# ScalarE normalises 18 raw tiles of the first step, the last sixteen roots are taken by VectorE, and the sigmoid table and two transposes move into the table phase

## The chip, the cores and the metric

The kernel runs on one core of one Trainium2 chip. The metric is the device time of one execution in microseconds (us). Engines: PE is TensorE, ACT is ScalarE, DVE is VectorE, POOL is GpSimd, SP is SyncE, which only issues transfers here.

## The reference

A graph layer on 6250 nodes with 128 features. Each node has 32 neighbours, whose normalised rows go through an LSTM in order; the last h is projected and added to x.

```python
h = jnp.maximum(_layernorm(x, axis=-1), 0.0)
deg = edge_index.shape[1] // n                  # 200000 // 6250 = 32
seq = h[edge_index[1]].reshape(n, deg, d)       # d = 128
def step(carry, x_t):
    h, c = carry
    gates = x_t @ w_ih.T + h @ w_hh.T + (b_ih + b_hh)
    i, f, g, o = jnp.split(gates, 4, axis=-1)
    c = sigmoid(f) * c + sigmoid(i) * jnp.tanh(g)
    h = sigmoid(o) * jnp.tanh(c)
# 32 steps from h = c = 0
return x + (h_last @ w_lin.T + b_lin)
```

The layer norm is (x - mean) / sqrt(var + 1e-5). Everything is float32.

## The kernel before

The nodes lie in 48 tiles of 128 and a tail of 106. Twelve groups of four tiles and the tail group are the thirteen units of a step; the tail stands seventh. Two steps form a pass, sixteen passes the run; the first and the last are unrolled, the others are a loop. Each engine has its own program in a fixed order, tied by semaphores.

*Table phase.* relu(layernorm(x)) @ w_ih.T is computed once per node and stored in device memory (`gate_table`, 512 numbers a row), tile by tile. VectorE takes statistics (L706, L714), makes a scale and a shift per row and normalises the tile (`norm_tile`, L747). TensorE transposes it (`transpose_tile`, L418), ScalarE applies the relu (`relu_tile`, L601), TensorE multiplies (`table_tile`, L424), ScalarE copies the row block out of PSUM (`copy_tile`, L606), SP stores it (L289). VectorE's work is written as numbered slots, one tile of x each; `STARTS` says at which slot the statistics of a chunk begin and how many tiles a slot takes. The root of the variance is taken for whole sets of tiles (`SETS`): `ask_roots` adds eps, ScalarE takes the square root (`take_roots`, L612), `take_scales` makes 1/root with one Newton step on VectorE.

*First step.* Since the table is not ready, GpSimd gathers raw rows of x for the first step (L365), 48 tiles that lie in slots 5 to 7 of the eight gather buffers (`first_x`). They need the same normalisation: VectorE takes their statistics and normalises them in place (`norm_first`, L753), part of them during the table phase, the rest between the first step's units. Their last 24 form the last set; its roots are asked for in unit r = 2 and ScalarE takes them there (`LAST_ASKED`). TensorE transposes four tiles of a group (`transpose_first`, L458) two units ahead, behind the products of unit r (`first_products`, L469 to L475); VectorE applies the relu (`relu_first`, L829).

*A unit* of any step: ScalarE applies tanh to the candidate (L633) and sigmoid to the gates (L627), VectorE forms input * candidate (`input_part_of`, L863 in the first step, L865 later), ScalarE takes tanh of the cell (L662), VectorE multiplies to h (`new_h`, L894). h is split in a rounded part (ScalarE, L666) and a low part (VectorE, `low_h`, L899).

*Later steps.* GpSimd gathers four table tiles per unit (L400) into one of eight buffers; TensorE transposes them into PSUM (L530) and adds the three products with the split h and the split weights (L542 to L544). GpSimd may fill slots 5, 6 and 7 for the first time only when the raw rows in them are transposed:

```python
elif slot >= FIRST_SLOT:
    pool.wait_ge(first_transposed, BIG // (SLOTS - FIRST_SLOT) * (slot - FIRST_SLOT + 1))
```

and a slot again when `rows_used` shows that TensorE has read it (L394). The first gather waits until the whole table is stored (L371).

## Time and profile before

| | us |
|---|---|
| three timed runs, median (lowest, highest) | 1983.31 (1981.4, 1984.21) |
| profiled execution | 1980.9 |
| its span, first to last instruction | 1979.1 |
| PE busy, share of the span | 1887.1, 95% |
| DVE busy | 1362.2, 69% |
| ACT busy | 1422.4, 72% |
| POOL busy | 1455.4, 74% |

Busy shares are means over a table phase of some 65 us, a first step of some 62 and 31 further steps of some 60. A matmul's busy time contains waiting in its pipeline, and the issue of a gather on POOL is not counted as busy.

### The profile page before, as it was taken

The page shows a single profiled execution, that of the slowest core. Times are in us where ns is not written, and L with a number is a line of the kernel's source. Part 1 is how long each engine was busy: PE and PEld are TensorE (multiplying, and loading weights), DVE is VectorE, ACT ScalarE, POOL GpSimd, SP SyncE. Part 2 cuts the span into 40 slices and gives each one's busy share as a digit, 9 for nine tenths or more (in the row PEclk, how much of TensorE's full clock was granted, in tenths as well). Part 3 has the DMA queues.
Part 4 walks back from the last instruction along what each step waited for, and adds up shares of the span by engine and source line. Part 5 has one row for each costly group of instructions (what it writes and reads, how often), then busy time and mean ns, then how long its engine had stood idle before and what let it go on. Part 6 is the DMA issues. An engine that isn't in the chain of part 4 may idle for free.

```text
span 1979.1 us, 41226 instructions
## 1 busy us (share of the span) xinstructions
PE 1887.1 (95%) x11166; PEld 1543.0 (78%) x11166; DVE 1362.2 (69%) x2388; ACT 1422.4 (72%) x2549; POOL 1455.4 (74%) x1543
## 2 busy tenths in 40 slices
PE   8789999999999999999999999999999999999998
PEld 3357788888888888777777787777887778887787
DVE  8667667776777676666666666666666666666665
ACT  6666777777777777777777777777777777777775
POOL 6746777777777777777777777777777777777774
PEclk9999999999999999999999999999999999999999
DMA  9746777777777777777777777777777777777776
GB/s 292 239 119 195 213 216 215 215 213 215 214 215 215 214 214 214 214 214 215 214 215 214 214 214 214 214 215 214 214 215 214 214 214 213 215 215 213 215 224 179
DMA packets 152408, 422.13 MB, mean 213 GB/s; under 512 B 33684, under 2 KB 46408, under 8 KB 152288
## 3 DMA queue, kind: packets, MB, share of 16 engines
q0 software_dynamic: 120656, 393.58, 67.2%
q1 hardware_dynamic: 31482, 27.17, 4.4%
q14 instruction: 104, 0.85, 0.1%
q10 hardware_dynamic: 150, 0.27, 0.1%
q8 instruction: 16, 0.26, 0.1%
HBM read 404.84 MB, written 16.06 MB: 213 GB/s over the span
## 4 chain that ended last, share of the span: by engine, by line
POOL 50%; issue 21%; DVE 12%; PE 8%; ACT 7%; DMA 1%; POOLq 1%; DVEq 0%; ACTq 0%; SPq 0%
POOL rows L400 50%; DVE cell L880 3%; ACT cell L633 3%; ACT ps L627 3%; DVE h_lo L899 3%; DVE input_part L865 3%; PE ps L424 2%; PE ps L530 2%; PE ps L542 1%; PE ps L543 1%; PE ps L544 1%; DVE ps L873 1%; ACT tanh_c L662 1%; PE ps L469 1%; PE ps L484 0%
## 5 line engine op out<-in xcount | busy, mean ns | idle before, releaser
L400 POOL DMA_INDIRECT rows<-gate_table,step_idx x1488 | 1407.9, 946 | 480.7 <-issue 446.8
L530 PE MATMUL ps<-ident,rows 128*128 128x128 f32 x5952 | 790.1, 274 | 52.6 <-DMA rows<-gate_table,step_idx 37.9
L530 PEld LDWEIGHTS ps<-ident,rows 128*128 128x128 f32 x5952 | 683.2, 141 | 199.7 <-issue 85.1
L627 ACT ACTIVATE ps<-ps,bias_cols 128x512 f32<-128x512 f32 (+1 forms) x1235 | 758.8, 636 | 56.0 <-PE ps L544 45.3
L542 PE MATMUL ps<-h_hi,w_hh_hi 128*128 128x512 f32 x1488 | 653.8, 439 | 0.0
L543 PE MATMUL ps<-h_lo,w_hh_hi 128*128 128x512 f32 x1488 | 589.0, 396 | 0.0
L544 PE MATMUL ps<-h_hi,w_hh_lo 128*128 128x512 f32 x1488 | 586.4, 394 | 0.0
L662 ACT ACTIVATE tanh_c<-cell 128x512 f32<-128x512 f32 (+1 forms) x416 | 252.0, 606 | 429.9 <-DVE cell L880 429.6
L894 DVE TENSOR_TENSOR ps<-ps,tanh_c 128x512 f32<-128x512 f32 x372 | 260.0, 699 | 276.9 <-ACT tanh_c L662 276.9
L873 DVE TENSOR_TENSOR ps<-ps,cell 128x512 f32<-128x512 f32 (+1 forms) x403 | 268.4, 666 | 197.6 <-ACT ps L627 197.6
L544 PEld LDWEIGHTS ps<-h_hi,w_hh_lo 128*128 128x128 f32 x1488 | 280.0, 188 | 69.1
L542 PEld LDWEIGHTS ps<-h_hi,w_hh_hi 128*128 128x128 f32 x1488 | 281.5, 189 | 35.0
L543 PEld LDWEIGHTS ps<-h_lo,w_hh_hi 128*128 128x128 f32 x1488 | 283.0, 190 | 32.8
L880 DVE TENSOR_TENSOR cell<-ps,input_part 128x512 f32<-128x512 f32 (+1 forms) x403 | 265.7, 659 | 42.5 <-DVE input_part L865 0.5
L633 ACT ACTIVATE cell<-ps,bias_cols 128x512 f32<-128x512 f32 (+1 forms) x416 | 269.2, 647 | 29.0 <-PE ps L469 14.3
L865 DVE TENSOR_TENSOR input_part<-ps,cell 128x512 f32<-128x512 f32 (+1 forms) x403 | 262.3, 651 | 34.1 <-ACT ps L627 33.2
L899 DVE TENSOR_TENSOR h_lo<-ps,h_hi 128x512 fp32r<-128x512 f32 x372 | 253.3, 681 | 14.9 <-ACT h_hi L666 14.9
L666 ACT ACTIVATE h_hi<-ps 128x512 fp32r<-128x512 f32 x372 | 221.8, 596 | 9.7 <-DVE ps L894 9.4
L365 POOL DMA_INDIRECT rows<-x,step_idx x48 | 45.9, 956 | 19.1 <-issue 14.0
L424 PE MATMUL ps<-w_ih_sb,feat 128*128 128x512 f32 (+1 forms) x98 | 50.6, 621 | 0.4 <-issue 0.3
L538 PE MATMUL ps<-h_tail,w_hh_sb 128*128 128x106 f32 x248 | 37.7, 275 | 0.0
L606 ACT ACTIVATE rows<-ps 128x512 f32<-128x512 f32 (+1 forms) x49 | 29.3, 597 | 9.6 <-DMA gate_table<-rows 7.0
(56 smaller groups left out, 365.8 us busy)
## 6 DMA issues: line engine op xcount, KB each, us to landing
tail_rows<-gate_table SPq DMA_DIRECT2D x3286, 2.0 KB
rows<-gate_table,step_idx POOLq DMA_INDIRECT x1488, 3.7
gate_table<-rows SPq DMA_DIRECT2D x49, 256.0 KB
out<-x_sb SPq DMA_DIRECT2D x12, 256.0 KB
x_sb<-x SPq DMA_DIRECT2D x3, 768.0 KB, 9.0
step_idx<-steps SPq DMA_DIRECT2D x32, 24.5 KB, 3.1
rows<-x,step_idx POOLq DMA_INDIRECT x48, 3.5
x_sb<-x SPq DMA_DIRECT2D x1, 512.0 KB, 5.3
```

The costliest lines, as they stand in the source:

```text
L400: pool.indirect_dma_start(rows[:, slot, j, :], None, table, bass.IndirectOffsetOnAxis(ap=step_idx[:, s, g * TPG + j:g * TPG + j + 1].bitca ...
L530: last = nc.tensor.matmul(ps[:, base + q, j * P:j * P + m], src[:, q * hid:(q + 1) * hid], ident[0:m, 0:m], start=(j == 0), stop=first_ste ...
L542: nc.tensor.matmul(acc, hi, h_hi[:, g, 0:n], start=False, stop=False, skip_group_check=True)
L543: nc.tensor.matmul(acc, hi, h_lo[:, g, 0:n], start=False, stop=False, skip_group_check=True)
L544: return nc.tensor.matmul(acc, lo, h_hi[:, g, 0:n], start=False, stop=True, skip_group_check=True)
L627: return nc.scalar.activation(bank, bank, ACT.Sigmoid, bias=bias_cols[:, q:q + 1])
L633: nc.scalar.activation(cell[:, GROUPS + k % 2, 0:n], ps[:, 4 * (k % 2) + CAND, 0:n], ACT.Tanh, bias=bias_cols[:, CAND:CAND + 1]).then_inc( ...
L662: nc.scalar.activation(tanh_c[:, k % 2, 0:n], cell[:, g, 0:n], ACT.Tanh).then_inc(tanh_c_ready, 1)
L865: product = nc.vector.tensor_tensor(input_part[:, buf, 0:n], gate, cand, ALU.mult)
L873: nc.vector.tensor_tensor(gate, gate, cell[:, g, 0:n], ALU.mult).then_inc(forget_part_done, 1)
L880: nc.vector.tensor_tensor(cell[:, g, 0:n], ps[:, 4 * buf + FORGET, 0:n], input_part[:, buf, 0:n], ALU.add).then_inc(cell_ready, 1)
L899: nc.vector.tensor_tensor(h_lo[:, g, :], ps[:, 4 * (k % 2) + OUTPUT, :], h_hi[:, g, :].bitcast(F32), ALU.subtract).then_inc(h_lo_ready, 1)
```

## The change

*Sets and slots.* The last set of raw tiles is 32 to 47 (sixteen) instead of 24 to 47, and VectorE's statistics of tiles 12 to 39 are put into earlier slots of the table phase; the loop has 49 slots instead of 53. Statistics of the last eight tiles stay in the first step, in units r = 0 and r = 2.

*Normalisation.* `ACT_TILES` lists 18 raw tiles that ScalarE normalises (`norm_first_act`, Identity with a scale and a bias): tiles 20 to 27 in the table phase and every odd tile from 29 on. Groups 7 to 11 are normalised in units r = 1, 5, 6, 7, 8 (`LATE_UNITS`), two tiles on each engine. VectorE's part now stands between the relu and the cell product of the next unit, ScalarE's between the candidate's tanh and the input's sigmoid.

*Roots.* For the last set VectorE guesses 1/root from the exponent bits and takes three Newton steps, in units r = 3 and r = 4; ScalarE takes no square root in the first step.

*Tables and transposes.* ScalarE runs a one-column sigmoid at tile 43 of the table phase, behind its last square root. The transposes of groups 0 and 1 stand before the last four tiles of the table phase, group 1 in another PSUM bank. The split of w_hh moves from the first step to slot 35.

```diff
-        SLOT_COUNT = 53
+        SLOT_COUNT = 49
+        ACT_NORMS = {40: [20], 41: [21], 44: [22], 45: [23], 47: [24], 48: [25, 26, 27]}
+        LATE_GROUP = 7
+        ACT_TILES = [f for tiles in ACT_NORMS.values() for f in tiles] + [
+            f for f in range(LATE_GROUP * TPG, full_tiles) if f % 2]
+        LATE_UNITS = {1: 7, 5: 8, 6: 9, 7: 10, 8: 11}
+        WARM_TILE = 43
+        SPLIT_SLOT = 35
...
+        def first_bank(r):
+            return INPUT if r == 1 else 4 * (first_units[r] % 2) + FORGET
...
+            def transpose_first(r):
+                by_act = sum(f < TPG * (r + 1) for f in ACT_TILES)
+                pe.wait_ge(first_normed, TPG * (r + 1) - by_act)
+                wait_from_one(pe, first_normed_act, by_act)
...
+            transpose_first(0)
+            transpose_first(1)
             four_tiles(full_tiles // 4 - 1)
             table_tile(full_tiles, 0, tail)
...
-                pe.wait_ge(first_feat_ready, r + 1)
+                pe.wait_ge(first_feat_ready, max(r + 1, 2))
...
+                if r == 1:
+                    pe.wait_ge(table_row_ready, n_tiles)
...
-            transpose_first(0)
-            transpose_first(1)
             passes(pe, gate_sums)
...
+            def norm_first_act(f):
+                col = first_col[f]
+                act.wait_ge(scales_ready, set_of["first", f] + 1)
+                nc.scalar.activation(first_x(f), first_x(f), ACT.Identity, bias=shift[:, col:col + 1],
+                                     scale=scale[:, col:col + 1]).then_inc(first_normed_act, 1)
...
+                if t == WARM_TILE:
+                    act.wait_ge(bias_copied, 1)
+                    nc.scalar.activation(warm[:, :], bias_cols[:, 0:1], ACT.Sigmoid)
+                for f in ACT_NORMS.get(t, []):
+                    norm_first_act(f)
...
+                    if raw in LATE_UNITS:
+                        r = LATE_UNITS[raw]
+                        for f in range(TPG * r, TPG * (r + 1)):
+                            if f in ACT_TILES:
+                                norm_first_act(f)
                     if early:
                         activate_input(*following)
...
-                    if raw_unit(i, k) and k == LAST_ASKED:
-                        take_roots(len(SETS) - 1)
...
+                if slot == SPLIT_SLOT:
+                    split_weights()
+                if slot >= SLOT_COUNT - 2:
+                    relu_first(slot - SLOT_COUNT + 2)
...
+            def better_root(step, out):
+                nc.vector.tensor_tensor(newton[:, cols], inv_root[:, cols], inv_root[:, cols], ALU.mult
+                                        ).then_inc(root_step, 1)
...
+            def guess_last_roots():
+                ask_roots(LAST)
+                dve.wait_ge(root_step, ROOT_OPS * LAST + 1)
+                nc.vector.tensor_scalar(inv_root[:, last_cols].bitcast(I32), var_eps[:, last_cols].bitcast(I32),
+                                        -0.5, ROOT_GUESS, ALU.mult, ALU.add).then_inc(root_step, 1)
+                better_root(2, inv_root)
...
+            def late_first_rows(r):
+                if r == 0:
+                    last_stats(BIG - 2)
+                if r == 2:
+                    last_stats(BIG - 1)
+                if r == 3:
+                    guess_last_roots()
+                if r == 4:
+                    take_last_scales()
+                if r in LATE_UNITS:
+                    g = LATE_UNITS[r]
+                    for f in range(TPG * g, TPG * (g + 1)):
+                        if f not in ACT_TILES:
+                            norm_first(f)
...
-                    if raw is not None and raw + 2 < BIG:
-                        relu_first(raw + 2)
+                    if raw is not None:
+                        if raw + 2 < BIG:
+                            relu_first(raw + 2)
+                        late_first_rows(raw)
                     if following and sched.first_step(*following):
                         input_part_of(*following)
...
-                    if raw is not None:
-                        last_first_rows(raw)
-                        known = known_first if raw <= LAST_ASKED else full_tiles
-                        for f in range(normed_first, min(known, TPG * (raw + 4))):
-                            norm_first(f)
-                            normed_first += 1
-                    if first_pass and k == TAIL_AT:
-                        split_weights()
```

How the instructions stand on the engines at three places follows; a row is a line of the kernel, the operation, what it writes and reads, its size, and a count of equal neighbours.

ScalarE at the end of the table phase and the start of the first step, before (L601 is the relu of a tile, L606 the copy of a table row block, L633 and L627 the first unit's tanh and sigmoids, L662 the tanh of its cell):

```order
L601 ACTIVATE feat<-ps 128x128
L606 ACTIVATE rows<-ps 128x512
L601 ACTIVATE feat<-ps 128x106
L606 ACTIVATE rows<-ps 128x512 x2
L606 ACTIVATE rows<-ps 106x512
L633 ACT_TABLE_LOAD
L633 ACTIVATE cell<-ps,bias_cols 128x512
L627 ACT_TABLE_LOAD
L627 ACTIVATE ps<-ps,bias_cols 128x512 x2
L662 ACTIVATE tanh_c<-cell 128x512
```

and now, first around tile 43 (L631 is the last square root, L652 the one-column sigmoid, L636 a normalisation), then the end:

```order
L631 ACTIVATE root<-var_eps 128x8
L620 ACTIVATE feat<-ps 128x128
L625 ACTIVATE rows<-ps 128x512
L652 ACT_TABLE_LOAD
L652 ACTIVATE warm<-bias_cols 128x1
L620 ACTIVATE feat<-ps 128x128
L625 ACTIVATE rows<-ps 128x512
L636 ACTIVATE rows<-rows,shift,scale 128x128
```

```order
L620 ACTIVATE feat<-ps 128x106
L625 ACTIVATE rows<-ps 128x512
L636 ACTIVATE rows<-rows,shift,scale 128x128
L625 ACTIVATE rows<-ps 128x512
L636 ACTIVATE rows<-rows,shift,scale 128x128 x3
L625 ACTIVATE rows<-ps 106x512
L665 ACTIVATE cell<-ps,bias_cols 128x512
L659 ACTIVATE ps<-ps,bias_cols 128x512 x2
L694 ACTIVATE tanh_c<-cell 128x512
```

One table load stands before the last tiles instead of two behind them, and normalisations stand between the copies.

TensorE at the end of the table phase, before (L418 transposes a tile of x, L424 is its product, L458 the raw transposes, L469 to L475 the first unit's products):

```order
L418 MATMUL ps<-ident,normed 128x128
L424 MATMUL ps<-w_ih_sb,feat 128x512
L418 MATMUL ps<-ident,normed 128x106
L424 MATMUL ps<-w_ih_sb,feat 128x512
L424 MATMUL ps<-w_ih_sb,feat 106x512
L458 MATMUL ps<-ident,rows 128x128 x8
L469 MATMUL ps<-first_feat,w_ih_sb 128x512
L472 MATMUL ps<-first_feat,w_ih_sb 128x512
```

and now (L471 the raw transposes, L435 and L441 the tile's transpose and product, L490 the first unit's first product):

```order
L471 MATMUL ps<-ident,rows 128x128 x8
L435 MATMUL ps<-ident,normed 128x128
L441 MATMUL ps<-w_ih_sb,feat 128x512
L435 MATMUL ps<-ident,normed 128x128
L441 MATMUL ps<-w_ih_sb,feat 128x512
L435 MATMUL ps<-ident,normed 128x128
L441 MATMUL ps<-w_ih_sb,feat 128x512
L435 MATMUL ps<-ident,normed 128x106
L441 MATMUL ps<-w_ih_sb,feat 128x512
L441 MATMUL ps<-w_ih_sb,feat 106x512
L490 MATMUL ps<-first_feat,w_ih_sb 128x512
```

The eight raw transposes moved ahead of the last four tiles, and the first product follows the table's last one directly.

VectorE in the first step around the roots, before (L719 adds eps, L894 is h, L829 the relu, L863 the cell product, L899 the low part of h, L726 to L739 the scales, L753 the normalisation):

```order
L719 TENSOR_SCALAR var_eps<-moments 128x24
L894 TENSOR_TENSOR ps<-ps,tanh_c 128x512
L829 TENSOR_SCALAR first_feat<-ps 128x512
L863 TENSOR_TENSOR cell<-ps,cell 128x512
L899 TENSOR_TENSOR h_lo<-ps,h_hi 128x512
L726 RECIPROCAL inv_root<-root 128x24
L728 TENSOR_TENSOR newton<-inv_root 128x24
L731 SCALAR_TENSOR_TENSOR newton<-newton,var_eps 128x24
L735 SCALAR_TENSOR_TENSOR scale<-newton,inv_root 128x24
L739 SCALAR_TENSOR_TENSOR shift<-moments,scale 128x24
L753 TENSOR_SCALAR rows<-rows,scale,shift 128x128 x4
L894 TENSOR_TENSOR ps<-ps,tanh_c 128x512
```

and now, in units r = 3 and r = 6 (L976 is h, L826 the relu, L755 adds eps, L911 the guess, L896 to L903 a Newton step, L945 the cell product, L981 the low part of h, L789 the normalisation):

```order
L976 TENSOR_TENSOR ps<-ps,tanh_c 128x512
L826 TENSOR_SCALAR first_feat<-ps 128x512
L755 TENSOR_SCALAR var_eps<-moments 128x16
L911 TENSOR_SCALAR inv_root<-var_eps 128x16
L896 TENSOR_TENSOR newton<-inv_root 128x16
L899 SCALAR_TENSOR_TENSOR newton<-newton,var_eps 128x16
L903 SCALAR_TENSOR_TENSOR inv_root<-newton,inv_root 128x16
L945 TENSOR_TENSOR cell<-ps,cell 128x512
L981 TENSOR_TENSOR h_lo<-ps,h_hi 128x512
```

```order
L976 TENSOR_TENSOR ps<-ps,tanh_c 128x512
L826 TENSOR_SCALAR first_feat<-ps 128x512
L789 TENSOR_SCALAR rows<-rows,scale,shift 128x128 x2
L945 TENSOR_TENSOR cell<-ps,cell 128x512
L981 TENSOR_TENSOR h_lo<-ps,h_hi 128x512
```

The extra work of a unit stands ahead of the cell product instead of behind the low part of h, and it is two normalisations instead of four.

## Rows read from the trace of the kernel before

**Rows 1.** The page: chain that ended last, and GpSimd's costliest group.
```profile
POOL 50%; issue 21%; DVE 12%; PE 8%; ACT 7%; DMA 1%; POOLq 1%; DVEq 0%; ACTq 0%; SPq 0%
...
L400 POOL DMA_INDIRECT rows<-gate_table,step_idx x1488 | 1407.9, 946 | 480.7 <-issue 446.8
```

**Rows 2.** Waits on GpSimd: waiting line, waited for, us in total, times, longest.
```profile
POOL rows L400 <- issue: 446.8, 1464, 0.7
...
POOL rows L400 <- PE ps L530: 16.0, 23, 5.3
```

**Rows 3.** Timeline, GpSimd: start, duration, line, operation, count, idle before it.
```profile
67.56 0.94 POOL L385 DMA_INDIRECT tail_rows<-gate_table,step_idx  x1 [1.09 <-DMA gate_table<-rows]
...
121.32 0.94 POOL L400 DMA_INDIRECT rows<-gate_table,step_idx  x1 [17.82 <-PE ps L458]
...
131.32 0.94 POOL L400 DMA_INDIRECT rows<-gate_table,step_idx  x1 [5.30 <-PE ps L530]
...
165.51 0.96 POOL L400 DMA_INDIRECT rows<-gate_table,step_idx  x1 [4.31 <-PE ps L530]
```

**Rows 4.** Timeline from the end of the table phase to the third unit.
```profile
63.51 0.60 ACT L606 ACTIVATE rows<-ps 106x512 f32<-106x512 f32 x1 [0.66 <-DMA gate_table<-rows]
...
64.72 1.02 PE L469 MATMUL ps<-first_feat,w_ih_sb 128*128 128x512 f32 x2
...
65.82 1.28 ACT L633 ACT_TABLE_LOAD   x1 [1.71 <-PE ps L469]
...
67.73 1.02 PE L469 MATMUL ps<-first_feat,w_ih_sb 128*128 128x512 f32 x2
67.82 1.28 ACT L627 ACT_TABLE_LOAD   x1
...
69.12 1.24 ACT L627 ACTIVATE ps<-ps,bias_cols 128x512 f32<-128x512 f32 x2
...
69.81 0.69 DVE L863 TENSOR_TENSOR cell<-ps,cell 128x512 f32<-128x512 f32 x1 [4.20 <-ACT ps L627]
...
72.54 1.13 PE L469 MATMUL ps<-first_feat,w_ih_sb 128*128 128x512 f32 x2 [1.63 <-DVE first_feat L829]
```

**Rows 5.** Timeline, the first step's last unit and the second step's first load.
```profile
124.62 1.02 PE L469 MATMUL ps<-first_feat,w_ih_sb 128*128 128x512 f32 x2
...
126.77 0.14 PEld L530 LDWEIGHTS ps<-ident,rows 128*128 128x128 f32 x1 [0.24 <-issue]
```

**Rows 6.** Waits on TensorE: raw transposes for normalised rows.
```profile
PE ps L458 <- DVE rows L753: 16.1, 5, 7.2
```

**Rows 7.** Timeline, VectorE's scales and normalisation in the first step; a short sigmoid.
```profile
87.02 0.29 DVE L726 RECIPROCAL inv_root<-root 128x24 f32<-128x24 f32 x1
...
88.26 1.11 DVE L753 TENSOR_SCALAR rows<-rows,scale,shift 128x128 f32<-128x128 f32 x4
...
98.47 0.31 ACT L627 ACTIVATE ps<-ps,bias_cols 128x106 f32<-128x106 f32 x1
```

**Rows 8.** Timeline of one unit of the first step.
```profile
74.66 0.67 DVE L894 TENSOR_TENSOR ps<-ps,tanh_c 128x512 f32<-128x512 f32 x1
...
75.24 0.68 DVE L829 TENSOR_SCALAR first_feat<-ps 128x512 f32<-128x512 f32 x1
...
75.83 0.68 DVE L863 TENSOR_TENSOR cell<-ps,cell 128x512 f32<-128x512 f32 x1
...
76.60 0.63 ACT L662 ACTIVATE tanh_c<-cell 128x512 f32<-128x512 f32 x1
...
77.03 0.86 DVE L706 BATCH_NORM_STATS2 stats<-rows 128x6 f32<-128x128 f32 x4
...
78.09 0.67 DVE L894 TENSOR_TENSOR ps<-ps,tanh_c 128x512 f32<-128x512 f32 x1
```

**Rows 9.** Stretches: us, TensorE busy (instructions), granted clock, DMA share, GB/s.
```profile
60.00:80.00 20.00, 16.73 (x56) 1.00 0.68 220
160.00:162.00 2.00, 2.00 (x8) 0.50 0.64 219
```

More of the change, by code:

```diff
@@ L16 @@
 TAIL_IDX_SLOT = 24
-LAST_ASKED = 2
 LOADED = 16
@@ L22 @@
 ROOT_OPS = 5
+ROOT_GUESS = 0x5F3759DF
 ROOT_SLOTS = 4
@@ L786, in _, with relu_first, split_weights @@
             nc.vector.tensor_copy(b_lin_all[:, :], ps[:, 1, 0:dim]).then_inc(bias_copied, 1)
-            normed_first = known_first = 0
+            def relu_first(r):
+                dve.wait_ge(first_transposed, r + 1)
+                nc.vector.tensor_scalar(first_feat[:, r % 2, :], ps[:, first_bank(r), :], 0.0, None, ALU.max
+                                        ).then_inc(first_feat_ready, 1)
+            def split_weights():
+                dve.wait_ge(weights_loaded, 32)
+                nc.vector.tensor_copy(w_hh_hi[:, :], w_hh_sb[:, :]).then_inc(w_split, 1)
+                dve.wait_ge(w_split, 1)
+                nc.vector.tensor_tensor(w_hh_lo[:, :], w_hh_sb[:, :], w_hh_hi[:, :].bitcast(F32), ALU.subtract
+                                        ).then_inc(w_split, 1)
+            early_norms = [f for f in range(LATE_GROUP * TPG) if f not in ACT_TILES]
             for slot in range(SLOT_COUNT):
@@ L807, in _ @@
                         take_scales(c)
-                        known_first += sum(u1 - u0 for s, u0, u1 in SETS[c] if s == "first")
+                        scaled = c
                 if not begun:
-                    for f in range(normed_first, min(known_first, normed_first + 2)):
-                        norm_first(f)
-                        normed_first += 1
+                    for f in early_norms[:2]:
+                        if set_of["first", f] <= scaled:
+                            norm_first(early_norms.pop(0))
+                if slot == SPLIT_SLOT:
+                    split_weights()
+                if slot >= SLOT_COUNT - 2:
+                    relu_first(slot - SLOT_COUNT + 2)
                 if slot == TAIL_IDX_SLOT:
@@ L816, in _ @@
                                             ).then_inc(tail_idx_scaled, 1)
+            assert not early_norms, early_norms
             def add_b_lin(g):
@@ L850, in split_weights, with last_stats @@
-            def split_weights():
-                dve.wait_ge(weights_loaded, 32)
-                nc.vector.tensor_copy(w_hh_hi[:, :], w_hh_sb[:, :]).then_inc(w_split, 1)
-                dve.wait_ge(w_split, 1)
-                nc.vector.tensor_tensor(w_hh_lo[:, :], w_hh_sb[:, :], w_hh_hi[:, :].bitcast(F32), ALU.subtract
-                                        ).then_inc(w_split, 1)
+            LAST = len(SETS) - 1
+            last_cols = set_cols[LAST]
+            def last_stats(r):
+                here = range(TPG * r, TPG * (r + 1))
+                dve.wait_ge(first_landed[r], 16 * TPG)
+                for u in here:
+                    row_stats("first", u)
+                for u in here:
+                    row_moments("first", u)
@@ new lines, in better_root @@
+            def better_root(step, out):
+                cols = last_cols
+                dve.wait_ge(root_step, ROOT_OPS * LAST + step)
+                nc.vector.tensor_tensor(newton[:, cols], inv_root[:, cols], inv_root[:, cols], ALU.mult
+                                        ).then_inc(root_step, 1)
+                dve.wait_ge(root_step, ROOT_OPS * LAST + step + 1)
+                nc.vector.scalar_tensor_tensor(out=newton[:, cols], in0=newton[:, cols], scalar=-0.5,
+                                               in1=var_eps[:, cols], op0=ALU.mult, op1=ALU.mult
+                                               ).then_inc(root_step, 1)
+                dve.wait_ge(root_step, ROOT_OPS * LAST + step + 2)
+                nc.vector.scalar_tensor_tensor(out=out[:, cols], in0=newton[:, cols], scalar=1.5,
+                                               in1=inv_root[:, cols], op0=ALU.add, op1=ALU.mult
+                                               ).then_inc(root_step, 1)
```

60 lines of the change are left out of this document (21 added, 39 removed).

## The prediction

> **What bounds the kernel now.** I read the chain of waits first. Half of it is GpSimd, and 21% more is "issue", time in which an engine waits for nothing that the profile shows; among the costliest groups GpSimd has one large one, the gathers of table rows (L400), 0.946 us each [rows 1]. The list of waits on GpSimd says why: of 1488 gathers 1464 waited for nothing but their own issue, 446.8 us in all, 0.305 each, so a gather comes every 1.25 us [rows 2]. A step has 48 of them, 60 us, and 31 steps make 1860 of the 1979 us. So the matmuls' 95% busy share misleads: the end is set by a gather queue that cannot go faster and whose length the change leaves alone. What can be gained is the time in which that queue stands still.
>
> The timeline of GpSimd shows where that is [rows 3]. Its first gather from the table starts at 67.56, when the table is stored. Then it stands three times: 17.82 before 121.32 (it waits until the raw rows of the first step's last group are transposed, L458, since they lie in the slot to be filled), 5.30 before 131.32 (until the first unit of the second step has used its rows, L530), and 4.31 before 165.51 (the same, behind the second step's tail). Less the usual 0.30 each that is 17.52 + 5.00 + 4.01 = 26.53 us. The other 21 waits for L530 hold little beyond their issue gap (16.0 in all less 5.3 and 4.3). All three are waits for TensorE, so the question is how much earlier TensorE gets through the first step.
>
> Next the first step itself. TensorE begins its products at 64.72 and comes to the second step at 126.77 [rows 4, 5]: 62 us for twelve units. The list of waits on TensorE has 16.1 us for normalised raw rows there, five waits, the longest 7.2 [rows 6].
>
> **The change, part by part.**
>
> *Table phase.* The eight raw transposes go ahead of the last four tiles. Four of them and three products make a unit of 3.01 us (64.72 to 67.73 [rows 4]); I give the eight 1.0 us, an estimate. ScalarE gets eight normalisations, one table load (1.28) and a one-column sigmoid (I allow 0.2). The trace has no such normalisation; the nearest rows are a sigmoid with a bias on 106 columns, 0.31 [rows 7], and a copy of 512 columns, 0.60 [rows 4]. 128 columns are close to the first: I take 0.33, so 8 x 0.33 + 1.28 + 0.2 = 4.1 us. Much lies beside other work: the load sits where TensorE does the raw transposes, and the copies wait for stores anyway (0.66 before the last one). I take the last copy, and with it GpSimd's start, 1.0 us later than now; the bounds are 0 and 4.1. Behind each ScalarE normalisation a relu or copy of the table is queued; the last four wait for scales that VectorE should have ready some 3 us before (an estimate from its slots). VectorE gets the weight split and more statistics in slots where it now waits for TensorE; I cost that at nothing, and at up to 2 us if its lead of four tiles is used up.
>
> The Trainium skill, "ScalarE: Activation LUTs", section "What ACT_TABLE_LOAD costs", adds a drain of some 1.38 us to each load, 2.66 in all. The trace shows 1.28 at 65.82 and nothing of a drain behind it (the load at 67.82 ends at 69.10, the sigmoid starts at 69.12 [rows 4]). By the page GpSimd would start 1.4 later. The same section gives about 0.09 us for each per-partition scale or bias, so about 0.48 for a normalisation by ScalarE; that would add 1.2 us over the four units below. By both the time would be 1964.9.
>
> *Start of the first step.* ScalarE now waits 1.71 us for the first product, loads the tanh table (1.28), then the sigmoid table (1.28) [rows 4]. Both loads go, since the one in the table phase serves both functions, and the products are ready when the last copy ends, at about 65.1. Tanh 0.69, sigmoid 0.65, so the first cell product starts at about 66.4 instead of 69.81: 3.4 earlier. The products of the third unit go from 72.54 to 69.15, the first h (1.4 behind the cell product) to 67.8.
>
> *The units.* A unit's loop through VectorE and ScalarE is read from 74.66 on [rows 8]: h to relu 0.58, relu to the cell product 0.59, that product 0.68, tanh 0.09 + 0.63, and 0.05 to the next h: 2.62. Four statistics now stand behind the low part of h and end the unit at 78.09; they cost 1.06 (78.09 - 77.03). The change puts its extra work between relu and cell product, so all of it adds:
> r0 and r2, statistics: 2.62 + 1.06 = 3.68 each.
> r3, five small operations, r4, seven. Five such took 1.24 (87.02 to 88.26 [rows 7]), 0.25 each: 3.86 and 4.36. The guess from exponent bits is no row of the trace; I take it for one of these.
> r1, r6, r7, r8, two normalisations on each engine. VectorE 2.62 + 2 x 0.26 (a quarter of four, 1.11 [rows 7]) = 3.1; ScalarE five activations that follow at 0.58 (two took 1.24 [rows 4]) + 0.66 = 3.5. ScalarE decides: 3.5. At 0.60 a normalisation it would be 4.0.
> r5 the same, with the tail unit behind it: 3.1 + 1.9, the latter an estimate, two thirds of 2.62 for its 106 columns: 5.0.
> Sum from the first h to the tenth: 2 x 3.68 + 3.86 + 4.36 + 4 x 3.5 + 5.0 = 34.6, so 67.8 + 34.6 = 102.4. The last relu ends 1.25 later, at 103.65; from the last unit's first product to the second step it is 126.77 - 124.62 = 2.15 [rows 5]: 105.8. TensorE comes to the second step D = 126.77 - 105.8 = 21.0 us earlier.
>
> The 7.2 us wait goes because no square root is taken in this step, the four others because a group is normalised one unit before its transposes stand in TensorE's queue. What is late next is VectorE's chain of new h, relu, extra work, cell product. In the new waits (scales by VectorE's root, ScalarE's share of a group) the next unit's input sigmoid is queued behind the normalisations on ScalarE, and the cell product on VectorE. Nothing on the DMA queues is moved; SP loads the next step's indices earlier, long before GpSimd asks for them.
>
> *What of D reaches the end.* GpSimd without its first two waits, and 1.0 later at the start, would come to the second of them at 131.32 - 22.52 + 1.0 = 109.8. The rows it waits for are free at 131.32 - 21.0 = 110.3. So the 17.52 is gone and 4.5 of the 5.0, and from there GpSimd runs 21.0 earlier, as TensorE does; at the third wait both are 21.0 earlier and GpSimd stands its 4.0 again. Saved: 21.0 us, TensorE's gain and no more. The profiled execution takes 1980.9 (span 1979.1 and 1.8 around it): 1959.9. It lies 2.4 below the median shown, 1983.3; from that median I predict **1962.3 us**.
>
> **The rivals.**
>
> *GpSimd never stands still.* In the second step TensorE works at half clock around the third wait: granted 0.50 between 160 and 162 [rows 9]. Some 5 us of it cost 2.5 (an estimate). If that fall does not come again, or the first step is faster than I think, the third wait shrinks until the gathers are one row from start to end: at most 26.5 - 1.0 = 25.5 saved, 1957.8. For it: the fall follows an idle stretch whose place shifts with the start. Against: the same sequence of units leads to it.
>
> *The late groups still hold TensorE.* Four groups are normalised only just in time (by my sum TensorE asks for the tenth group within 0.1 us of its end). If each of the four waits remains (16.1 - 7.2 = 8.9 us [rows 6]), 12 are saved: 1971. For it: the idle then also brings the lower clock, as now. Against: with a unit of lead a late group costs its lateness, not the whole loop.
>
> *Slower: the first step at 1.2 GHz.* TensorE's granted clock falls to 0.50 in stretches, as above. A unit of TensorE takes 3.01 at full clock (64.72 to 67.73 [rows 4]), 6.0 at half. If the clock stayed low from the table's end on, twelve units and the tail would take 74 us, and the second step begin 11 us later than now: 1994. It decides from 8 of 12 units on: 8 x 6.0 + 4 x 3.5 + 1.9 = 64, against 62 now. Against it: the clock is full from 60 to 80, through the table's end and the first units [rows 9], and what follows is the 7.2 us wait, which goes. The Trainium skill, "TensorE: Matmul & The Clock Gate", section "Part 1: The HAM clock gate", says that the throttled clock is the default and activity releases it; the full clock of the busy stretch from 60 to 80 agrees.
>
> *No change.* GpSimd's three waits do not shrink, because something other than the first step frees the slots. The releasers named are TensorE's lines, so I give it little: 1983.
>
> **How the numbers follow.** Forecast 0.47 (alone 1960 to 1965), gathers without a gap 0.27, late groups 0.18, no change 0.04, slower 0.04. A change of under 0.2%, 4 us, cannot be told from none. Faster is the first three, 0.92; same 0.04; slower 0.04. The range: the lower end is the full 26.5, 1956.8, the upper one 13 saved, 1970, which takes in the bounds of GpSimd's start (4.1), of the normalisations (4.0 for a unit: 2.0) and part of the late groups.
>
> **What would show it.** In the new profile: no table load after the table phase; no wait of 7 us for normalised rows; the second step from about 106 on; the first wait of GpSimd gone, the second under 1 us, the third about 4. A first step of over 50 us, or a start of the table's gathers after 72, would make the prediction wrong, and so would gathers further apart than 1.25 us.

## The result, and the profile after

The changed kernel takes 1961.2 us (median of 4 runs, 1960.16 to 1962.38) and the kernel before, timed beside it, 1982.36 (1980.98 to 1984.21). The ratio is 0.9893, with a 95% interval from 0.9876 to 0.991, so the change gains about 21 us. The forecast was 1962.3, in a range from 1956.8 to 1970. The profiled execution took 1960.5, with a span of 1958.7 against 1979.1.

The page of the changed kernel, the chain and GpSimd's costliest group, answers to [rows 1]:

```profile
POOL 47%; issue 21%; DVE 14%; ACT 10%; PE 5%; DMA 1%; SPq 1%; POOLq 1%; DVEq 0%; ACTq 0%
...
L417 POOL DMA_INDIRECT rows<-gate_table,step_idx x1488 | 1409.5, 947 | 457.8 <-issue 447.6
```

The bound is still the same queue of 1488 gathers. The idle time ahead of them fell from 480.7 to 457.8, by 22.9. The table's gathers start 0.6 later and the gathers are 1.6 longer in all (1409.5 against 1407.9), which leaves 20.7; the span fell by 20.4.

The timeline of GpSimd in the changed kernel (start, duration, line, operation, count, idle before it), the places where it stands longer than usual, answers to [rows 3]:

```profile
68.17 0.95 POOL L402 DMA_INDIRECT tail_rows<-gate_table,step_idx  x1 [2.12 <-DMA gate_table<-rows]
...
109.60 0.94 POOL L417 DMA_INDIRECT rows<-gate_table,step_idx  x1 [0.45 <-issue]
...
141.88 0.95 POOL L417 DMA_INDIRECT rows<-gate_table,step_idx  x1 [2.41 <-PE ps L551]
...
203.74 0.95 POOL L417 DMA_INDIRECT rows<-gate_table,step_idx  x1 [1.67 <-PE ps L551]
```

The wait of 17.82 is gone and the one of 5.30 is 0.45. The third, 4.31 before, is 2.41, and there is a fourth of 1.67, which before had none.

The timeline of the changed kernel from the table load to the third unit answers to [rows 4]:

```profile
57.41 1.28 ACT L652 ACT_TABLE_LOAD   x1
58.70 0.20 ACT L652 ACTIVATE warm<-bias_cols 128x1 f32<-128x1 f32 x1
...
59.45 0.49 ACT L636 ACTIVATE rows<-rows,shift,scale 128x128 f32<-128x128 f32 x1
...
64.12 0.64 ACT L625 ACTIVATE rows<-ps 106x512 f32<-106x512 f32 x1
64.60 0.74 ACT L665 ACTIVATE cell<-ps,bias_cols 128x512 f32<-128x512 f32 x1
...
65.92 0.69 DVE L945 TENSOR_TENSOR cell<-ps,cell 128x512 f32<-128x512 f32 x1 [3.45 <-ACT ps L659]
...
69.04 1.02 PE L490 MATMUL ps<-first_feat,w_ih_sb 128*128 128x512 f32 x2
```

The load at 57.41 is the last one. The tanh follows the last copy (64.12) at once, and the first cell product starts at 65.92 instead of 69.81. Of the Trainium skill's drain behind a load ("ScalarE: Activation LUTs", section "What ACT_TABLE_LOAD costs") nothing shows here either: 57.41 + 1.28 = 58.69, and the next activation starts at 58.70.

The waits on TensorE (waiting line, waited for, us in total, times, longest) and its first weight load of the second step answer to [rows 6] and [rows 5]:

```profile
PE ps L471 <- DVE rows L789: 0.8, 2, 0.5
```

```profile
105.05 0.14 PEld L551 LDWEIGHTS ps<-ident,rows 128*128 128x128 f32 x1 [0.24 <-issue]
```

Five waits of 16.1 became two of 0.8, and TensorE comes to the second step at 105.05, 21.7 earlier than the 126.77 of before. Of this, 3.9 lies ahead of the first cell product (69.81 and 65.92) and 17.8 behind it (from that product to the second step it was 56.96 and is 39.13).

TensorE's clock over its first step differs too. The first row is of the kernel before (us, TensorE busy with instructions, granted clock, DMA share, GB/s), the second of the changed kernel (the same, with PEld, DVE, ACT and POOL behind TensorE):

```profile
60.00:126.77 66.77, 47.36 (x128) 0.87 0.52 161
```

```profile
60.00:105.00 45.00, 40.55 (x123) 18.26 (x122) 36.10 (x93) 40.65 (x83) 32.73 (x35) 1.00 0.71 214
```

Two of the new units on VectorE and ScalarE in the changed kernel, r = 3 with five small operations and a late one with two normalisations on each engine:

```profile
78.10 0.70 DVE L976 TENSOR_TENSOR ps<-ps,tanh_c 128x512 f32<-128x512 f32 x1 [0.16 <-ACT tanh_c L694]
...
79.30 0.16 DVE L755 TENSOR_SCALAR var_eps<-moments 128x16 f32<-128x16 f32 x1
79.50 0.17 DVE L911 TENSOR_SCALAR inv_root<-var_eps 128x16 int32<-128x16 int32 x1
...
80.23 0.68 DVE L945 TENSOR_TENSOR cell<-ps,cell 128x512 f32<-128x512 f32 x1
...
81.66 0.70 DVE L976 TENSOR_TENSOR ps<-ps,tanh_c 128x512 f32<-128x512 f32 x1 [0.16 <-ACT tanh_c L694]
```

```profile
94.24 0.70 ACT L665 ACTIVATE cell<-ps,bias_cols 128x512 f32<-128x512 f32 x1
94.81 0.89 ACT L636 ACTIVATE rows<-rows,shift,scale 128x128 f32<-128x128 f32 x2
95.58 0.67 ACT L659 ACTIVATE ps<-ps,bias_cols 128x512 f32<-128x512 f32 x1
96.15 0.61 ACT L698 ACTIVATE h_hi<-ps 128x512 fp32r<-128x512 f32 x1
96.63 0.69 ACT L659 ACTIVATE ps<-ps,bias_cols 128x512 f32<-128x512 f32 x1
97.20 0.66 ACT L694 ACTIVATE tanh_c<-cell 128x512 f32<-128x512 f32 x1
97.81 0.69 ACT L665 ACTIVATE cell<-ps,bias_cols 128x512 f32<-128x512 f32 x1
```

The five small operations take 0.93 in all (79.30 to 80.23), 0.19 each, not 0.25. In the late unit ScalarE has next to no gap: from tanh to tanh it is 97.81 - 94.24 = 3.57, of which a pair of normalisations holds 0.77.

### The profile page after: what moved, and what is told of

Same layout as the page of the kernel before. It is cut to its first block, busy times and chain, and to the rows that moved or that the text cites. A ratio compares the mean times of both kernels' runs of the same rounds, so it can differ in the third digit from the quotient of the medians.

```text
span 1958.7 us, 41238 instructions
## 1 busy us (share of the span) xinstructions
PE 1877.7 (96%) x11166; PEld 1536.7 (78%) x11166; DVE 1360.5 (69%) x2382; ACT 1424.3 (73%) x2565; POOL 1457.0 (74%) x1543
## 4 chain that ended last, share of the span: by engine, by line
POOL 47%; issue 21%; DVE 14%; ACT 10%; PE 5%; DMA 1%; SPq 1%; POOLq 1%; DVEq 0%; ACTq 0%
POOL rows L417 47%; DVE cell L962 4%; ACT cell L665 4%; DVE input_part L947 4%; ACT ps L659 4%; DVE h_lo L981 4%; PE ps L551 1%; PE ps L441 1%; DMA gate_table<-rows 1%; ACT tanh_c L694 1%; DVE ps L955 1%; PE ps L563 1%; PE ps L565 1%; PE ps L564 1%; DVE ps L976 1%
## 5 line engine op out<-in xcount | busy, mean ns | idle before, releaser
L417 POOL DMA_INDIRECT rows<-gate_table,step_idx x1488 | 1409.5, 947 | 457.8 <-issue 447.6
L976 DVE TENSOR_TENSOR ps<-ps,tanh_c 128x512 f32<-128x512 f32 x372 | 260.3, 700 | 276.8 <-ACT tanh_c L694 276.7
L981 DVE TENSOR_TENSOR h_lo<-ps,h_hi 128x512 fp32r<-128x512 f32 x372 | 253.5, 681 | 14.7 <-ACT h_hi L698 14.7
L441 PE MATMUL ps<-w_ih_sb,feat 128*128 128x512 f32 (+1 forms) x98 | 51.0, 626 | 0.2 <-ACT feat L620 0.2
```

Source lines behind the costliest of these rows:

```text
L417: pool.indirect_dma_start(rows[:, slot, j, :], None, table, bass.IndirectOffsetOnAxis(ap=step_idx[:, s, g * TPG + j:g * TPG + j + 1].bitca ...
L976: nc.vector.tensor_tensor(dst, gate, tanh_c[:, buf, 0:n], ALU.mult).then_inc(h_computed, 1)
L981: nc.vector.tensor_tensor(h_lo[:, g, :], ps[:, 4 * (k % 2) + OUTPUT, :], h_hi[:, g, :].bitcast(F32), ALU.subtract).then_inc(h_lo_ready, 1)
```

## The experiments

Each kernel was timed beside the kernel before. That had medians of 1980.4 (beside the repeat, the run without the table load, the one with the roots by ScalarE and the first one with b_lin moved), 1981.0 (beside the last three) and 1980.3 (beside the other four). "Second step" is the start of TensorE's first weight load there; waits of GpSimd are given whole, with the usual 0.30. The edits are against the changed kernel, and differences are to its repeat, unless another is named.

A profile's span can be taken apart: the start of GpSimd's first table gather, the idle time ahead of its 1488 gathers, the time of the gathers themselves, and some 23 us more (22.8 to 23.9 in all profiles here). An edit on TensorE's way can act on the first two; the third changed by up to 5 us between profiles (1407.2 to 1412.5) with no edit to account for it. Where medians and waits disagree, the idle time is the better witness.

**The changed kernel again** (no edit).

> The changed kernel once more, as the reference for the runs beside it. Expected 1961 (1960 to 1963). In its profile the granted clock around 135 to 142 us tells whether the half clock of the kernel before was left out by chance (then it comes and goes between profiles, and GpSimd's third wait is 2 or 4 us) or for good.

Measured: 1960.11 (1959.47 to 1960.91), ratio 0.9901 [0.9886, 0.9917]; second step 105.17; waits 0.49, 2.91, 1.12. The waits repeat but not their sizes. This is TensorE's clock by stretches (us, then busy us of PE, PEld, DVE, ACT and POOL with instructions, granted clock, DMA share, GB/s), first in the profile of the result, then in this one:

```profile
136.00:138.00 2.00, 1.20 (x12) 0.96 (x11) 1.44 (x3) 0.36 (x1) 1.70 (x2) 1.00 0.68 176
138.00:140.00 2.00, 2.00 (x13) 1.53 (x11) 1.21 (x3) 1.69 (x6) 1.17 (x2) 1.00 0.73 217
```

```profile
136.00:138.00 2.00, 1.41 (x11) 1.01 (x10) 1.57 (x3) 0.23 (x2) 1.70 (x2) 0.65 0.67 197
138.00:140.00 2.00, 2.00 (x8) 1.71 (x8) 1.08 (x3) 1.69 (x6) 1.29 (x2) 0.50 0.71 201
```

The same kernel ran these stretches once at 2.4 GHz (granted 1.00) and once partly at 1.2 (0.50). The half clock goes with a third wait 0.5 longer and a fourth 0.55 shorter, and the idle time ahead of the gathers is the same (457.8 and 457.5), so it moved the idle time and cost nothing that shows.

**No table load in the table phase.** The sigmoid table is loaded where it is first used again.

```diff
-        WARM_TILE = 43
+        WARM_TILE = None
```

> The one-column sigmoid at tile 43 is left out, so the tanh and the sigmoid table are loaded behind the table phase again. Theory (the end follows TensorE's way through the first step): the first tanh waits for both loads, 2 x 1.28, the last copies come up to 1.5 earlier than with the warm load, the second step begins 1.5 to 2.5 later, and the time is 1.5 to 2.5 us above the changed kernel. Rival (the loads lie beside other work, and GpSimd's gather queue has slack): second step no more than 0.5 later, same time within 0.5.

Measured: 1961.54 (1960.88 to 1962.22), ratio 0.9907 [0.9892, 0.9923]; second step 108.39, 3.2 later than in the repeat; waits 3.64, 2.59, 1.75. The two loads stand in the path again:

```profile
65.00 1.28 ACT L665 ACT_TABLE_LOAD   x1
66.30 0.69 ACT L665 ACTIVATE cell<-ps,bias_cols 128x512 f32<-128x512 f32 x1
67.00 1.28 ACT L659 ACT_TABLE_LOAD   x1
```

Two loads and the gaps beside them are 2.6, and the last copy did not come earlier for the missing load, as I had expected, but at 64.40 instead of 64.12. So the first cell product starts 2.9 later (68.99, in the repeat 66.05), and the second step 3.2 later, more than expected. The median rose by 1.4 only, but GpSimd's idle time rose by the full delay, 461.1 against 457.5, so the theory's path to the end holds. The gathers of this profile took 1.0 less in all, and two medians of the changed kernel itself differ by 1.1 (1961.2 and 1960.1).

**The last roots by ScalarE**, one unit later than before, in place of the guess and its refinement on VectorE.

```diff
+                    if raw == 3:
+                        take_roots(len(SETS) - 1)
...
                 if r == 3:
-                    guess_last_roots()
+                    ask_roots(LAST)
                 if r == 4:
-                    take_last_scales()
+                    take_scales(LAST)
```

> The last sixteen roots are taken by ScalarE's square root again, asked for in unit r = 3 and used in r = 4; VectorE does 6 small operations instead of 12. Theory: two table loads and the root, 2.8 us, stand in ScalarE's chain of r = 3, VectorE saves 1.2; second step 1.5 to 2.5 later, time 1.5 to 2.5 above the changed kernel. Rival (the wait of 7.2 us of the kernel before was the price of the root's trip itself): 5 to 7 us later and TensorE falls to half clock behind the wait, time 6 or more above.

Measured: 1963.62 (1961.63 to 1964.81), ratio 0.992 [0.9904, 0.9935]; second step 107.79, 2.6 later; waits 2.38, 2.54, 1.95. ScalarE loads twice, at 79.99 and 81.52, 1.28 each, and VectorE stands 3.13 for the tanh. The small operations that stand there in the changed kernel take some 0.2 each. So the delay is near the theory's, and the rival's 5 to 7 did not come. The time is 3.5 above the repeat, more than the theory's 2.5; the table's first gather also came 0.7 later, at 69.00, where the edit doesn't reach. TensorE's waits for normalised rows (L471) are as small as without the square root:

```profile
PE ps L471 <- DVE rows L791: 1.0, 3, 0.4
```

**All late normalisations by VectorE**, ScalarE's share only in the table phase.

```diff
-        ACT_TILES = [f for tiles in ACT_NORMS.values() for f in tiles] + [
-            f for f in range(LATE_GROUP * TPG, full_tiles) if f % 2]
+        ACT_TILES = [f for tiles in ACT_NORMS.values() for f in tiles]
```

> ScalarE keeps its eight normalisations of the table phase; in the units r = 1, 5, 6, 7, 8 VectorE normalises all four tiles. Theory (a ScalarE normalisation took 0.48 us, the pair 0.87, so ScalarE already sets those units at 3.5 to 3.7; VectorE with 2.62 + 4 x 0.26 = 3.66 would set them as long): second step within 0.8 of the changed kernel's 105.1, time 0 to 1 above it. Rival (sharing the group between the engines is what shortens the units): 5 x 0.52 = 2.6 later, time 2 to 2.6 above.

Measured: 1961.19 (1960.11 to 1961.99), ratio 0.99 [0.9884, 0.9915]; second step 108.01, 2.8 later; waits 2.36, 2.60, 1.70. The delay is larger than the theory's 0.8. But 0.9 of it lies ahead of the first cell product (66.95, in the repeat 66.05), which the edit doesn't reach; the other 1.9 is between theory and rival (2.6). It holds a stretch from 88 to 90 at a granted clock of 0.50, and TensorE waited 1.7 for normalised rows (three waits). In time the split between the engines is worth no more than the 1.1 to the repeat, and the two ranges overlap.

**The first eight transposes behind the table phase again.**

```diff
-            transpose_first(0)
-            transpose_first(1)
             four_tiles(full_tiles // 4 - 1)
             table_tile(full_tiles, 0, tail)
+            transpose_first(0)
+            transpose_first(1)
```

> The transposes of raw groups 0 and 1 stand behind the table phase again, as in the kernel before (their banks stay as changed). Theory (ScalarE's last copy gates the first tanh, and comes earlier by what TensorE saves): last copy 0.5 to 0.9 earlier, first product 1.4 later, second step 0 to 1 later, time within 1 of the changed kernel. Rival (the early transposes are what brings the first step forward): second step 2 to 3 later, time 2 or more above.

Measured: 1962.47 (1962.07 to 1965.33), ratio 0.9907 [0.9892, 0.9922]; second step 107.55, 2.4 later; waits 2.94, 2.87, 0.38. My theory missed: it took the transposes for work that fits in either place, and the rival was right. TensorE's timeline in this kernel:

```profile
57.78 0.27 PE L435 MATMUL ps<-ident,normed 128*128 128x128 f32 x1
59.23 1.13 PE L441 MATMUL ps<-w_ih_sb,feat 128*128 128x512 f32 x2 [1.18 <-ACT feat L621]
...
63.12 1.04 PE L471 MATMUL ps<-ident,rows 128*128 128x128 f32 x8
65.69 1.13 PE L491 MATMUL ps<-first_feat,w_ih_sb 128*128 128x512 f32 x2 [1.53 <-DVE first_feat L827]
```

While ScalarE loads its table TensorE stands 1.18 for a relu; in the changed kernel the eight transposes run just there (57.17 to 58.21). At the table's end they and the wait for the relu behind them are then in the path, and the first product starts at 65.69 instead of 63.02. The last copy, at 64.22, is where it was. Of this profile's span, 4.0 us lie in gathers that were longer (949 ns), which the edit doesn't touch; the idle time is 2.0 above the repeat's.

**VectorE's late normalisations behind the low part of h again**, where the kernel before had them.

```diff
                 if r == 4:
                     take_last_scales()
+
+            def rest_of_late_rows(r):
                 if r in LATE_UNITS:
...
                     if is_split(i, k):
                         low_h(i, k)
+                    if raw is not None:
+                        rest_of_late_rows(raw)
```

> The changed kernel, but VectorE's two normalisations of a late group stand behind the low part of h again, as in the kernel before; which unit normalises which group, and ScalarE's share, stay. Theory (their place is what counts: behind the low part of h they hang on the rounding that ScalarE does after the next unit's tanh and sigmoid, so on products that stand behind the transposes which wait for them, a closed loop): TensorE waits 1 to 2 us for each of groups 8 to 11, second step 4 to 8 later, granted clock falls in the first step, time 4 to 8 above the changed kernel. Rival (as I gave it in the prediction: a group is normalised a unit ahead, that is enough): second step within 0.6, time within 0.6.

Measured: 1966.48 (1965.96 to 1967.75), ratio 0.993 [0.9916, 0.9943]; second step 112.12, 7.0 later (0.4 of it ahead of the first cell product, where the edit doesn't reach); waits 3.49 and 3.60 in the first and second step, then 4.33. The waits on TensorE, and one unit on all three engines:

```profile
PE ps L471 <- DVE rows L789: 5.8, 3, 2.2
```

```profile
95.16 0.66 PE L471 MATMUL ps<-ident,rows 128*128 128x128 f32 x4 [2.21 <-DVE rows L789]
...
95.66 1.51 PE L490 MATMUL ps<-first_feat,w_ih_sb 128*128 128x512 f32 x2
...
97.21 0.69 ACT L665 ACTIVATE cell<-ps,bias_cols 128x512 f32<-128x512 f32 x1 [2.32 <-PE ps L490]
...
98.67 1.42 PE L496 MATMUL ps<-first_feat,w_ih_sb 128*128 128x512 f32 x2
...
99.50 0.59 ACT L698 ACTIVATE h_hi<-ps 128x512 fp32r<-128x512 f32 x1
...
100.22 0.68 DVE L983 TENSOR_TENSOR h_lo<-ps,h_hi 128x512 fp32r<-128x512 f32 x1
...
100.81 0.59 DVE L789 TENSOR_SCALAR rows<-rows,scale,shift 128x128 f32<-128x128 f32 x2
...
101.46 0.65 PE L471 MATMUL ps<-ident,rows 128*128 128x128 f32 x4 [1.37 <-DVE rows L789]
...
101.95 0.59 PE L490 MATMUL ps<-first_feat,w_ih_sb 128*128 128x512 f32 x1
```

Read it backwards: the products at 101.95 stand in TensorE's queue behind transposes that wait for the normalisation at 100.81; that stands behind the low h, which needs ScalarE's rounding (99.50); the rounding stands behind a tanh and a sigmoid of the next unit's products, those of 95.66 to 98.67. So each unit's products wait for the last unit's products: a closed loop over three engines. Waits like those of the kernel before return by this edit alone (2.21, 1.37 and 2.21; before, four of 2.24 and the one of 7.2), with the same units of lead as in the changed kernel. Its range is 5 us clear of the repeat's. Not all of the 7.0 is waiting: behind the wait at 95.16 the granted clock fell to 0.51 (96 to 98), and the products from 95.66 to 100.09 took 4.43, where the three pairs of the next unit took 2.74 at full clock.

**The addition of b_lin moved**, in the second step, from behind the low h to between the new cell and the new h.

```diff
                         new_cell(i, k)
+                        if first_pass:
+                            add_b_lin(sched.group(k))
...
-                    if first_pass and k >= sched.width:
-                        add_b_lin(sched.group(k))
```

> The changed kernel, but the addition of b_lin in the second step (0.6 us of VectorE per unit, twelve units) stands between the new cell and h, where VectorE waits 0.76 for tanh, instead of behind the low part of h. Theory (after the change GpSimd's rest of 2.1 + 1.4 us in two waits is due to the second step's units, 5.17 us each by this addition, against 5.0 for four gathers): units shrink to about 4.6, both waits go, time 3 to 3.5 below the changed kernel. Rival (the waits come from the tail unit's place and TensorE's wait for the low part of h, whatever VectorE adds): time within 0.7 of the changed kernel.

Measured: 1956.58 (1955.62 to 1958.25), ratio 0.9885 [0.9869, 0.9901], 3.5 below the repeat of the changed kernel. The third and fourth waits are gone; past the start GpSimd's longest is

```profile
109.77 0.94 POOL L417 DMA_INDIRECT rows<-gate_table,step_idx  x1 [0.57 <-issue]
```

Why: VectorE from h to h in the second step of the changed kernel, then with this edit.

```profile
127.96 0.70 DVE L976 TENSOR_TENSOR ps<-ps,tanh_c 128x512 f32<-128x512 f32 x1 [0.76 <-ACT tanh_c L694]
...
130.30 0.68 DVE L876 TENSOR_TENSOR x_sb<-x_sb,b_lin_all 128x512 f32<-128x512 f32 x1
...
133.13 0.70 DVE L976 TENSOR_TENSOR ps<-ps,tanh_c 128x512 f32<-128x512 f32 x1 [0.76 <-ACT tanh_c L694]
```

```profile
130.90 0.70 DVE L976 TENSOR_TENSOR ps<-ps,tanh_c 128x512 f32<-128x512 f32 x1 [0.16 <-ACT tanh_c L694]
...
134.62 0.68 DVE L876 TENSOR_TENSOR x_sb<-x_sb,b_lin_all 128x512 f32<-128x512 f32 x1
135.47 0.70 DVE L976 TENSOR_TENSOR ps<-ps,tanh_c 128x512 f32<-128x512 f32 x1 [0.16 <-ACT tanh_c L694]
```

A unit takes 133.13 - 127.96 = 5.17, more than the 5.0 of its four gathers (4 x 1.25), so the units fall behind and GpSimd waits for its slots. In the gap where VectorE waits for the tanh (0.76, now 0.16) the addition costs nothing and a unit takes 4.57.

**The kernel before with that one edit.**

> The kernel before with nothing but the b_lin addition of the second step moved between new cell and h. Theory: the first two waits of GpSimd stay (17.5 and 5.0), the third (4.0) goes, time 3.5 to 4 below the kernel before. Rival (the third wait comes from TensorE's idle stretch at the tail unit and the half clock behind it): third wait stays over 2 us, time within 1.5 of the kernel before.

Measured: 1977.28 over 11 runs (1975.62 to 1981.57) against 1980.28, ratio 0.9985 [0.9976, 0.9994]. That is 3.0 less, where 3.5 to 4 was expected; the idle time is 3.6 less (477.1 against 480.7). The waits of 18.13 and 5.30 stay, and the third has gone, with the half clock of [rows 9]. So the 4.3 of before came from the addition too. Whether the half clock, which went with it, made that wait longer isn't separated: it was 4.31 in the kernel before, and 2.41 and 2.91 in two profiles of the changed kernel.

**The edit of b_lin again** (the same kernel), beside the last two.

> The changed kernel with the b_lin addition between new cell and h, once more beside the next two. Expected 1956.5 (1955.5 to 1958), no wait of GpSimd over 0.6 us after its first table gather.

Measured: 1957.83 (1956.31 to 1957.97), ratio 0.9885 [0.9869, 0.9902]; second step 105.22, one wait, 0.57.

**With that edit, statistics and roots of the first step behind the low h again**, the normalisations staying ahead.

```diff
             def late_first_rows(r):
+                if r in LATE_UNITS:
+                    g = LATE_UNITS[r]
+                    for f in range(TPG * g, TPG * (g + 1)):
+                        if f not in ACT_TILES:
+                            norm_first(f)
+
+            def rest_of_late_rows(r):
                 if r == 0:
...
                         low_h(i, k)
+                    if raw is not None:
+                        rest_of_late_rows(raw)
```

> As the one before it, and the statistics of r = 0 and r = 2 and the root's operations of r = 3 and r = 4 stand behind the low part of h, beside the tanh, instead of ahead of the cell product. The first step should get 1 to 2 us shorter. Theory (GpSimd now stands only 0.3 us between its first and its last gather, so TensorE's gain reaches the end no more): second step 1 to 2 earlier, time within 0.6 of the kernel without it. Rival (the end still follows TensorE): 1 to 2 us less.

Measured: 1956.07 (1955.1 to 1956.38), ratio 0.9875 [0.9858, 0.9891]. The second step starts at 104.49, 0.7 earlier than in the kernel without it (1.0 counted from the first cell product, the low end of what was expected), and GpSimd's longest wait after the start is 0.32; its idle time is 453.6 against 453.7. So place matters for what TensorE waits for, the normalisations, and little for the rest, and what TensorE gains here no longer reaches the end. The 1.8 to its neighbour isn't in the spans of the two profiles, which are both 1954.5.

**With the edit of b_lin, no table load in the table phase** (`WARM_TILE = None` on top of it).

> The kernel with the b_lin addition in the gap, without the one-column sigmoid of the table phase. It made the second step 3.2 us later in the changed kernel. Theory (lateness passes to the end as a wait of GpSimd before its second use of a slot, and in full, 3 us): that wait is 3.2 to 3.6, no other appears, time 2.5 to 3.5 above. Rival (with shorter units in the second step TensorE makes the lateness good before GpSimd needs the slot): wait under 1.5, time within 1.

Measured: 1959.26 (1958.67 to 1959.63), ratio 0.9891 [0.9875, 0.9908]; spans 1957.8 against 1954.5. GpSimd's timeline:

```profile
104.80 0.94 POOL L417 DMA_INDIRECT rows<-gate_table,step_idx  x1 [1.31 <-PE ps L471]
...
113.18 0.94 POOL L417 DMA_INDIRECT rows<-gate_table,step_idx  x1 [3.68 <-PE ps L551]
```

The theory's wait is there, 3.68, and nothing later gives it back: the profiles differ by 3.3. A wait of 1.31 ahead of it was not expected; GpSimd began 0.7 earlier here, at 67.54. The medians differ by 1.4, between what theory and rival expected, so for the time this run decides nothing; for the place of the wait it does.

## Why the prediction was right, point by point

- **The bound and the sum.** GpSimd's gathers stayed the bound at 1.25 us each, and TensorE's gain was the right measure: 21.7 against 21.0.
- **Table phase.** GpSimd's start was to come 1.0 later and came 0.6 later. Two profiles of the changed kernel have 68.17 and 68.25, but those of the roots, the split and the place, whose edits lie behind the table phase, have 68.9 to 69.2, so some of it no edit explains. ScalarE's normalisation was mis-sized: 0.33 taken from [rows 7], 0.49 measured (59.45). The Trainium skill's charge for a scale and a bias in the section named above gave 0.48, and the trace agrees.
- **Start of the first step.** Cell product 66.4 forecast, 65.92 measured; third unit's products 69.15 and 69.04; first h 67.8 and 67.31.
- **The units.** From the first h to the tenth 34.6 was forecast and 101.46 - 67.31 = 34.15 measured, and r0 and the units with two normalisations on each engine were right within 0.2. Errors cancelled: small operations were cheaper (r3 3.56 for 3.86, r4 4.00 for 4.36), the normalisation on ScalarE dearer, the rounding beside it cheaper (0.48 from start to start).
- **The waits of TensorE.** They went, but the reasons were wrong. The prediction said that four of them go "because a group is normalised one unit before its transposes stand in TensorE's queue". That lead is the same before and after, and the run with the normalisations behind the low h has it too, yet its waits are up to 2.2 again and 7.0 us of TensorE's gain are lost. What removed them is the place in VectorE's program, ahead of the cell product and out of the loop through ScalarE. The second step came 3.2, 2.6, 2.8, 2.4 and 7.0 later when one part each was undone (table load, roots, split, transposes, place): at most 18.0 of the 21.7, though these need not add. Moving the split of w_hh and the statistics of tiles 12 to 39 was not undone by itself.
- **The wait of 7.2.** The prediction said that it goes "because no square root is taken in this step". The run with the roots by ScalarE takes one there, with two loads, and its waits for normalised rows are 1.0 in all; TensorE stood 4.0 for a low part of h instead, and came 2.6 later. So the missing square root is a part of the reason at most. In the kernel before, the transposes that stood 7.2 needed tiles 24 to 27, which were in the last set; in the changed kernel that set begins at tile 32, and ScalarE normalises 24 to 27 in the table phase. That this removed the rest of the wait is argued from the code; it was not put back by itself.
- **The clock.** Behind its waits TensorE ran products of the kernel before at 1.2 GHz, mean granted clock 0.87 from 60 to 126.77; in the changed kernel it was 1.00 from 60 to 105. In four units before, the three pairs of products took 4.32, 3.75, 3.90 and 4.44 instead of 2.74, some 5.5 more in all (an estimate from the starts and ends of their rows). The prediction's sum of unit loops leaves this time out of the new first step without naming it as a part of the gain.
- **GpSimd's first two waits.** 0 and 0.5 forecast beyond the usual 0.30, none and 0.15 measured.
- **The third wait: mis-sized.** "GpSimd stands its 4.0 again" was 2.1, and a fourth wait of 1.4 that no step had foreseen took most of the difference back. That the two errors met is luck. The prediction put some 2.5 of the wait down to the half clock of [rows 9]. The runs show the addition of b_lin as its cause: with it moved, the wait goes in the kernel before as in the changed one, and the changed kernel has it at 2.4 GHz too. The sum stood because both kernels lose about as much here, 4.0 before and 3.5 now.
- **The rivals.** Gathers without a gap (1957.8) is what the edit of b_lin reaches, not the change. Late groups holding TensorE (1971) is the way that the run with the normalisations behind the low h went (1966.5). Nothing of a first step at 1.2 GHz or of no change was seen.

The fastest kernels here are those with b_lin in the gap and the early table load, 1956.1 to 1957.8, which beat the kernel before and the changed one.

## What to carry to other kernels

Where one engine's queue holds an instruction that waits, ask what stands behind it and whether the awaited work hangs on that: moving the work ahead of what closes the loop was worth 6.4 us, sharing it between two engines no more than 1.1. Small work that belongs to no path goes where its engine already waits for another, and a unit should be measured against the rate of the queue that sets the end: 5.17 against 5.0 cost 3.6 to 3.8 us of that queue's idle time, 4.57 nothing. When the time changes by less than the engine's lateness, look at the idle time of the bounding queue before you look for slack: without the early table load it held the whole delay, while the median showed less than half.

## What the runs showed of the hardware

The mean gather took between 946 and 949 ns in profiles of kernels that issue the same ones: over 1488 of them up to 5.3 us (1407.2 to 1412.5), as much as the parts tested here, and no edit explains it. The half clock comes and goes between two executions of one kernel (136 to 140, above), so a wait that lies beside it needs a second profile before it is put down to the clock.
